# Writing out the expert stage's 64 certain tiles, with VectorE's operations of two tiles interleaved

## The diff under test

The first 64 tiles (SURE = 64 = 8 rounds) are written out on all five engines, with constant semaphore counts and slices; the loop starts at round 8. On VectorE, `m_scale` is split in `m_gated` and `m_residual`. The gating product of tile t-4 now stands between the two activation steps of tile t-1, the residual sum behind the second, and the copy of the transposed hidden values behind that; this order holds in the loop too. The end of the stage is reordered in the same way.

```diff
--- before.py
+++ after.py
@@ -287,6 +287,7 @@
         START_BANKS = (ps_a[:, :], ps_c[:, :], sc[1][:, 0:N], sc[1][:, N:])
         FFN_BANKS = (sc[0][:, 0:N], sc[0][:, N:], sc[1][:, 0:N], sc[1][:, N:])
         AHEAD = 3
+        SURE = TOKENS // 128
         TABLE_STEPS = 16
 
         block = ctx.enter_context(nc.Block())
@@ -325,7 +326,7 @@
 
         def later_rounds(eng, last_round, tile):
 
-            with eng.Fori(1, ROUNDS) as i:
+            with eng.Fori(SURE // R, ROUNDS) as i:
                 with eng.If(last_round >= i):
                     for r in range(R):
                         tile(Step(r, R, i), r)
@@ -407,8 +408,8 @@
                 need(sp, m_y_sb, t.at(1, 1 - R))
                 sp.dma_start(mx[r], rows_dram[bass.ds(at, 128), :]).then_inc(m_in[r], 16)
 
-            for r in range(R):
-                load_tile(Step(r), r, first_rows[r] if r < AHEAD else None)
+            for n in range(SURE):
+                load_tile(Step(n), n % R, first_rows[n] if n < AHEAD else None)
             last_round = load_last_round(sp)
             later_rounds(sp, last_round, load_tile)
             load_tile(Step(R, R, last_round), 0)
@@ -517,8 +518,8 @@
                                       m_y[r % RY], None, bounds_check=TOKENS - 1, oob_is_err=False)\
                     .then_inc(m_out[r % RY], 16)
 
-            for r in range(R):
-                scatter_tile(Step(r), r)
+            for n in range(SURE):
+                scatter_tile(Step(n), n % R)
             last_round = load_last_round(pool)
             later_rounds(pool, last_round, scatter_tile)
             for r in range(RY):
...
@@ -642,8 +644,8 @@
                 m_copy_id(t, r)
 
             m_copy_xT(Step(0), 0)
-            for r in range(R):
-                tile(Step(r), r)
+            for n in range(SURE):
+                tile(Step(n), n % R)
             later_rounds(act, load_last_round(act), tile)
 
 
@@ -1097,10 +1099,12 @@
             v.tensor_scalar(skipped[:, :], skipped[:, :], float(TOKENS), None, ALU.mult).then_inc(t_skip, 1)
 
 
-            def m_activate(t, r):
+            def m_activate(t, r, between=None):
                 dve.wait_ge(m_tanh, t.at(1, 1))
                 v.scalar_tensor_tensor(m_t[r % 2][:, :], m_t[r % 2][:, :], 1.0, sc[r % 2][:, 0:I], ALU.add, ALU.mult)\
                     .then_inc(m_act, 1)
+                if between is not None:
+                    m_gated(*between)
                 dve.wait_ge(m_act, t.at(2, 1))
                 need(dve, m_hT_ps, t.at(1, -1))
                 v.scalar_tensor_tensor(m_h[r % 2][:, :], m_t[r % 2][:, :], 0.5, sc[r % 2][:, I:2 * I], ALU.mult, ALU.mult)\
@@ -1111,27 +1115,31 @@
                 need(dve, m_y_ps, t.at(1, -1))
                 v.tensor_copy(m_hT[r % 2][:, :], pv[1][:, 0:I]).then_inc(m_hT_sb, 1)
 
-            def m_scale(t, r):
+            def m_gated(t, r):
 
                 dve.wait_ge(m_y_ps, t.at(1, 1))
                 if t.reg is not None or t.add >= RY:
                     dve.wait_ge(m_out[r % RY], out_count(t))
                 v.tensor_tensor(m_y[r % RY], m_y_bank[r % 2][:, 0:D], mx[r][:, ROW_GATE:ROW_GATE + D], ALU.mult)\
                     .then_inc(m_y_mul, 1)
+
+            def m_residual(t, r):
+
                 dve.wait_ge(m_y_mul, t.at(1, 1))
                 v.tensor_tensor(m_y[r % RY], m_y[r % RY], mx[r][:, ROW_Z:ROW_Z + D], ALU.add).then_inc(m_y_sb, 1)
 
             def tile(t, r, first=False):
 
+                old = None if first and r < 4 else (t.plus(-4), (r - 4) % R)
                 if not (first and r < 1):
-                    m_activate(t.plus(-1), (r - 1) % R)
+                    m_activate(t.plus(-1), (r - 1) % R, old)
+                if old is not None:
+                    m_residual(*old)
                 if not (first and r < 2):
                     m_copy_hT(t.plus(-2), (r - 2) % R)
-                if not (first and r < 4):
-                    m_scale(t.plus(-4), (r - 4) % R)
-
-            for r in range(R):
-                tile(Step(r), r, first=True)
+
+            for n in range(SURE):
+                tile(Step(n), n % R, first=n < R)
             last_round = load_last_round(dve)
             later_rounds(dve, last_round, tile)
 
@@ -1139,12 +1147,15 @@
 
                 return Step(R - n, R, last_round), -n % R
 
-            m_activate(*last(1))
+            m_activate(*last(1), last(4))
+            m_residual(*last(4))
+            m_copy_hT(*last(2))
+            m_gated(*last(3))
+            m_residual(*last(3))
+            m_copy_hT(*last(1))
             for n in (2, 1):
-                m_copy_hT(*last(n))
-                m_scale(*last(n + 2))
-            for n in (2, 1):
-                m_scale(*last(n))
+                m_gated(*last(n))
+                m_residual(*last(n))
 
 
         @block.tensor
```

More of the change, by code:

```diff
@@ L636, in m_copy_id @@
                 k = slice(t.add, t.add + 1) if t.reg is None else bass.ds(t.at(1, 0), 1)
-                nc.scalar.activation(m_id[r][:, :], mx[r][:, ROW_ID:ROW_ID + 1].bitcast(I32), ACT.Identity, bias=skipped[:, k])                    .then_inc(m_id_ready, 1)
+                nc.scalar.activation(m_id[r][:, :], mx[r][:, ROW_ID:ROW_ID + 1].bitcast(I32), ACT.Identity, bias=skipped[:, k])\
+                    .then_inc(m_id_ready, 1)
             def tile(t, r):
```

## The computation

```python
xs = x * scores                                  # sigmoid of the top logit
tokens_per_expert = jnp.zeros((E,), jnp.int32).at[topk_ids].add(1)     # E = 32
order = jnp.argsort(topk_ids)
sorted_x = xs[order]
g = _grouped_mm(sorted_x, routed_gate_w, tokens_per_expert)            # 128 -> 256
u = _grouped_mm(sorted_x, routed_up_w, tokens_per_expert)
d = _grouped_mm(jax.nn.silu(g) * u, routed_down_w, tokens_per_expert)  # 256 -> 128
routed_out = d[inv]
...
x = x + gb * (shared_out + routed_out)
```

## The kernel as it stood

| | before |
|---|---|
| median of 3 runs | 924.12 us (922.61 to 924.13) |
| profiled execution | 926.26 us |
| its span | 924.5 us |
| TensorE busy | 853.2 us (92%) |
| VectorE busy | 668.3 us (72%) |
| ScalarE busy | 665.8 us (72%) |
| granted TensorE clock, mean of the span | 0.966 |
| chain that ended last, shares | PE 75%, DVE 15%, issue 5%, ACT 2%, DMA 2% |

### Profiler output for the unedited kernel

How to read it: one execution, slowest core, us unless ns; L and a number is a source line. 1 busy time by engine, 2 the same in 40 slices (tenths; PEclk the granted TensorE clock), 3 DMA queues, 4 the chain that set the end, 5 groups by cost and what they waited for, 6 DMA issues and landing times.

```text
span 924.5 us, 19322 instructions
## 1 busy us (share of the span) xinstructions
PE 853.2 (92%) x5753; PEld 390.6 (42%) x5754; DVE 668.3 (72%) x2287; ACT 665.8 (72%) x1044; POOL 223.1 (24%) x297
## 2 busy tenths in 40 slices
PE   3699999999999999999999999999999659999993
PEld 1223434343444343434434343434333336666662
DVE  8455968686776869596968687786845448898883
ACT  1498888889898989798888889898989214444440
POOL 2000121221303031212121221303021224455553
PEclk9599999999999999999999999999999769999997
DMA  3995010100102010101010110101010733455540
GB/s 103 328 303 176 2 54 6 48 31 23 54 1 54 1 53 1 53 1 54 2 54 9 45 35 19 54 1 48 1 47 1 228 96 108 131 143 138 137 137 26
DMA packets 42097, 64.87 MB, mean 70 GB/s; under 512 B 5038, under 2 KB 31815, under 8 KB 42000
## 3 DMA queue, kind: packets, MB, share of 16 engines
q1 hardware_dynamic: 35168, 46.32, 18.2%
q0 software_dynamic: 6656, 16.93, 5.1%
q10 hardware_dynamic: 176, 0.40, 0.1%
HBM read 40.11 MB, written 24.56 MB: 70 GB/s over the span
## 4 chain that ended last, share of the span: by engine, by line
PE 75%; DVE 15%; issue 5%; ACT 2%; DMA 2%; SPq 1%; POOL 0%; DVEq 0%; POOLq 0%; ACTq 0%
PE pv L1255 21%; PE sc L1244 13%; PE sc L1432 8%; PE ps_a L1189 5%; DVE stack L752 4%; PE ps_c L1328 3%; PE pv L1263 3%; PE ps_a L1205 3%; PE ps_a L1319 2%; PE ps_a L1320 2%; PE ps_c L1289 2%; PE pv L1439 2%; PE ps_c L1448 2%; PE ps_a L1448 2%; DVE ffn_t L878 2%
## 5 line engine op out<-in xcount | busy, mean ns | idle before, releaser
L545 ACT ACTIVATE arena<-sc 128x1024 f32<-128x1024 f32 x512 | 511.5, 1036 | 97.8 <-PE sc L1244 97.8
L1255 PE MATMUL pv<-arena,vx 128*16 128x512 f32 x2048 | 271.8, 603 | 0.3 <-ACT arena L545 0.2
L1244 PE MATMUL sc<-arena 32*128 32x512 f16 x1024 | 182.7, 387 | 5.4 <-ACT arena L545 3.6
L1244 PEld LDWEIGHTS sc<-arena 32*128 32x128 f16 x1024 | 45.6, 91 | 220.4 <-issue 127.6
L516 POOL DMA_INDIRECT out<-o_tok,m_id x80 | 78.6, 982 | 85.1 <-DVE o_tok L1122 57.2
L1432 PE MATMUL sc<-wgu,qk_sq 128*128 x160 | 88.5, 636 | 0.2 <-DVE qk L1106 0.2
L488 POOL DMA_INDIRECT expert_rows<-rows,place_i x64 | 63.9, 999 | 76.3 <-DVE rows L890 51.3
L627 ACT ACTIVATE qk<-sc 128x256 f32<-128x256 f32 x80 | 30.7, 383 | 61.7 <-PE sc L1432 48.3
L706 DVE TENSOR_TENSOR qk<-ps_a,wn_all 128x256 f32<-128x256 f32 x61 | 25.7, 422 | 60.9 <-ACT qk_sq L550 60.9
L1255 PEld LDWEIGHTS pv<-arena,vx 128*16 128x16 f32 x2048 | 33.5, 94 | 59.4 <-issue 38.2
L472 POOL TENSOR_SCALAR score<-score 128x4 f32<-128x4 f32 x16 | 5.2, 325 | 221.0 <-ACT score L574 221.0
(11 more groups left out here) (239 smaller groups left out, 1392.5 us busy)
## 6 DMA issues: line engine op xcount, KB each, us to landing
stack<-expert_rows SPq DMA_DIRECT2D x51, 194.0 KB, 2.4
expert_rows<-tmp_c SPq DMA_DIRECT2D x2, 3104.0 KB, 25.1
mod_c<-mod_rows SPq DMA_DIRECT2D x16, 256.0 KB
wgu<-in_L_ffn_routed_gate_w SPq DMA_DIRECT2D x1, 4096.0 KB, 23.8
wgu<-in_L_ffn_routed_up_w SPq DMA_DIRECT2D x1, 4096.0 KB, 35.0
hT<-expert_rows SPq DMA_DIRECT2D x10, 194.0 KB
h_a<-expert_rows SPq DMA_DIRECT2D x10, 194.0 KB, 2.4
vx<-expert_rows SPq DMA_DIRECT2D x10, 194.0 KB
```

What stands on the lines that cost most here:

```text
L545: nc.scalar.activation(probs[s % NP], sc[s % 2][:, :], ACT.Exp, scale=c_reg).then_inc(exp_done, 1)
L1244: last = te.matmul(sc[s % 2][:, n * N:(n + 1) * N], qks[p][q, 1, g, t * 128:(t + 1) * 128], qks[p][q, 0, g, :], start=True, stop=True)
L1255: last = te.matmul(pv[g % 2][32 * j:32 * j + 16, :], vx[p][:, t, g * HG + j, :], probs[(2 * u + j // 2) % NP][:, j % 2 * N:(j % 2 + 1) * N ...
```

## Measured

Change in run time: -1.5%.

The changed kernel takes 908.85 us (median of 5 runs, 907.68 to 911.05) against 924.04 us (5 runs, 920.92 to 924.13): ratio 0.9848, 95% interval 0.983 to 0.9866, or 15.2 us less. The profiled execution after took 910.4 us, its span 908.6 us; the one before 926.26 us and 924.5 us.

| stretch | before, us | after, us | less, us |
|---|---|---|---|
| start to the first tile | 758.68 | 756.78 | 1.90 |
| first 8 tiles | 14.52 | 14.37 | 0.15 |
| the 56 tiles that left the loop | 103.48 | 93.67 | 9.81 |
| the 16 tiles still in the loop, to the last product | 28.51 | 25.70 | 2.81 |
| from there to the end | 19.31 | 18.08 | 1.23 |

The account below looks back on a forecast made before the run. TensorE's free pace of 1.64 us a tile was the bound: 56 tiles in 91.8 us, 11.6 less. Some 1 us gained and 1 us given back elsewhere; 924.1 - 11.6 = 912.5 us, 8 times in 10 between 909 and 918.

Parts of the forecast that it names:

- TensorE's own pace: Expert stage: TensorE starts a gate-and-up product every 1.64 us where nothing holds it; 56 tiles then take 91.8 us.
- the slot can be loaded sooner: Expert stage: the residual ends earlier in the step, so the slot it frees can be loaded sooner; no size given.
- The dependence on VectorE: VectorE, expert tiles: dependent operations are part of its 1.72 us round; interleaving two tiles gives 1.45 to 1.5 us.
- The loop's arithmetic and turns: First seven loop passes: register arithmetic and turns are held in the 1.85 us a tile, beside VectorE's 1.72.
- The tiles left in the loop: Two remaining loop passes: they should gain some 1 us from the new order.
- the first late loads: First loads of tiles that still come late, with the end of the stage: perhaps 1 us given back.
- The strongest way to the other side: Straight code: instruction supply stalls, two 1.1 us stops per eight-tile stretch, cost 15.8 us, ending at 928; slower overall 0.05.

## Review

### Why the prediction was right in direction and too small

The prediction forecast 912.5 us, 11.6 us less, and the kernel came to 908.85, 15.2 less, just under the lower bound of 909. The way was right; the main reason given for it was not. That the forecast came as near as it did is in part luck: it was worked out from TensorE's own pace, 1.64 us for a tile, and that pace bounds the gain whichever wait is removed. Three other kernels, which rid TensorE of nearly all its waits for loads, ended at 908.4 to 908.6 us.

**The main cause is that a tile's slot is freed earlier.** In the old order VectorE summed the residual last, behind the copy of the hidden values; SyncE then loaded the next rows into the slot, and TensorE used them 2.60 us after the issue in the median, while a load takes 2.4 us in the median and single ones longer. The change put the sum ahead of the copy, and the load has 3.35 us. Moving the sum back behind the copy, with all else of the change kept, gave 914.57 us and 6.1 us of TensorE waiting for such loads, against 0.9 us. Keeping the old order, written out, and giving the loads 16 slots instead of 8 gave 908.59 us, where the same kernel with 8 slots had 922.16. The prediction said in one sentence that the slot can be loaded sooner, and gave it no price.

The Trainium skill bears on the length of such a load: its "DMA: Bandwidth & Descriptors" counts about 2.0 us for a DMA whatever its size (the section on the anatomy of one DMA, a fit for those that GpSimd issues) plus its bytes at 436 GB/s, an estimate of 2.5 us for 194 KB; the trace's 2.4 on SyncE's queue agrees. The Trainium skill's "Perfetto Trace Analysis" (Optimization Strategy) says that the same gap repeating on the engine that should be saturated can mean that there is no room for the next tile, by the number of buffers or the size of tiles. The number of buffers agrees with the run with 16 slots, 908.59 us where 8 slots took 922.16.

**The dependence on VectorE** was the step that failed. The prediction read VectorE's 1.72 us for a tile as set in part by dependent operations, which interleaving would cut to 1.45 or 1.5. With the residual early but both dependent pairs side by side again the kernel took 908.55 us: interleaving as such is worth nothing that was measured. The dependent starts are real (0.44 us against 0.33 for an independent operation), but the five operations come round in 1.64 us with them, which is TensorE's own pace. The 1.72 us held, beside them, a wait for TensorE's transposes: the copy started 0.41 us after the operation ahead of it, just after the transposes ended (769.83 and 0.38, so 770.21), where one round earlier it started after 0.34. The rows that were read did not show it; these of the kernel before do:

```profile
768.19 0.42 DVE L1106 SCALAR_TENSOR_TENSOR qk<-qk,sc 128x256 f32<-128x256 f32 x1
768.53 0.42 DVE L1112 COPY qk_sq<-pv 128x256 f32<-128x256 f32 x1
...
769.83 0.38 PE L1439 MATMUL pv<-ident,qk 128*128 128x128 f32 x2
769.84 0.42 DVE L1106 SCALAR_TENSOR_TENSOR qk<-qk,sc 128x256 f32<-128x256 f32 x1
...
770.25 0.42 DVE L1112 COPY qk_sq<-pv 128x256 f32<-128x256 f32 x1
```

**The loop's arithmetic and turns** were given the part of the 1.85 us for a tile that lay above VectorE's 1.72, or some 7 us over 56 tiles. Writing the tiles out with the old order gave 922.16 us, ratio 0.9998 (0.998 to 1.0016): nothing. On top of the new order it shortens the 56 tiles by 2.1 us in the traces, and a turn costs some 0.6 us of TensorE there. That a turn cost nothing while loads were late, since the loads caught up in it, fits these numbers but was only argued.

**The sizes.** For the 56 tiles 11.6 us were forecast and 9.8 came: three steps still met a late load (0.3 to 0.45 us each), and the entry of the loop took 0.8 us. The tiles left in the loop gave 2.8 us instead of 1, as the order helps them as much as the others: the new order with the whole loop kept took 910.49 us. The end of the stage gave 1.2 us, where it was to lose 1 us together with the first late loads. In the profiled pair 1.9 us more lie ahead of the expert stage and are not the change's.

**The strongest way to the other side**, stalls in the supply of straight code, did not come as stops of 1.1 us: most steps of the written-out tiles are 1.63 or 1.64 us. (Fourteen such stops are 15.4 us, not the 15.8 given for them; the end is 928 us either way.) The supply of code may show in another place: each of the three late loads that TensorE still met was under way together with a packet of the instruction queue, and the last section has more on that.

### What to carry to other kernels

When a buffer's next load is triggered by an operation late in a pipeline, compare the time from the issue of the load to its use with the load's time to landing, not only the busy engines: here 2.60 against 2.4 us decided. The profile need not name such a wait: in the trace of the kernel before, no wait of TensorE's weight loads in the 56 tiles is put down to a load of rows, though 17 of them start within 0.12 us of the landing of theirs. Two cures came to the same time: the freeing operation earlier in its engine's order, or more buffers. And before a change of several parts is credited to the part that is largest in the code, run each part alone; here the 56 tiles written out were worth nothing without the order.

### What the runs showed of the hardware

Loads of the same 194 KB through SyncE's queue do not land alike: the median is 2.4 us, but in the kernel with the sum behind the copy one was used 4.2 us after its issue by a TensorE that had waited 1.49 us for it. There the median from issue to use was 2.58 us, a margin of 0.2 us over the median load, and TensorE waited for a load seven times in 56 tiles; with one of 0.9 us it waited three times, in the changed kernel.

The long loads have something in common. Over the 56 tiles, in the six kernels with 8 slots taken together, 27 loads took 2.7 us or more. Each of them had a packet of the instruction queue under way, and no load without one took more than 2.6 us. Those packets are few. The part of the profile on DMA queues shows them (packets, MB, share), here in the kernel with the sum behind the copy, from 775 to 865 us:

```profile
q8 instruction: 5, 0.08, 0.5%
q14 instruction: 10, 0.08, 0.3%
```

In the loop of the kernel before, from 790 to 885 us, the same part has no such packet, and the longest load took 2.6 us. Not every load with a packet took longer, and no run tests whether the packets are what delays the loads.

On VectorE an operation that reads the result of the one ahead of it started 0.44 us after that one (128 x 256), and an independent one of the same size 0.33 us after. A turn of the loop showed on TensorE as about 0.6 us.
